# Layer-norm sums as identity products on TensorE, squares on GpSimd and VectorE, and a new order at the end of attention

**Trace summary.** How to read it: one execution, slowest core, us unless ns; L and a number is a source line. 1 busy time by engine, 2 the same in 40 slices (tenths; PEclk the granted TensorE clock), 3 DMA queues, 4 the chain that set the end, 5 groups by cost and what they waited for, 6 DMA issues and landing times.

```text
span 368.7 us, 6780 instructions
## 1 busy us (share of the span) xinstructions
PE 231.7 (63%) x2452; PEld 194.9 (53%) x2452; DVE 273.5 (74%) x731; ACT 137.3 (37%) x464; POOL 188.2 (51%) x170
## 2 busy tenths in 40 slices
PE   0081889100588875877774564786877998999500
PEld 0071778000577774767664554685875766666200
DVE  0099773799788887974776967776897998988660
ACT  0111222100122322226571634229976665566300
POOL 1005070477777777777777777300008146938700
PEclk9999999755599998799596969699999999999955
DMA  9989993136993333333336363432069830000297
GB/s 134 171 297 160 184 238 84 43 110 155 297 301 106 108 104 100 100 100 103 100 101 153 104 159 101 115 59 60 12 140 229 193 62 0 3 1 2 57 214 184
DMA packets 60416, 45.58 MB, mean 124 GB/s; under 512 B 37920, under 2 KB 54176, under 8 KB 60000
## 3 DMA queue, kind: packets, MB, share of 16 engines
q1 hardware_dynamic: 52064, 25.94, 33.5%
q0 software_dynamic: 6144, 16.79, 15.0%
q10 hardware_dynamic: 2176, 2.43, 3.7%
HBM read 28.49 MB, written 16.65 MB: 122 GB/s over the span
## 4 chain that ended last, share of the span: by engine, by line
DVE 42%; PE 33%; POOL 8%; issue 7%; DMA 5%; ACTq 1%; ACT 1%; DVEq 0%
PE ps_q L882 9%; POOL ring L446 8%; DVE bn L636 5%; PE ps_t L882 5%; DMA bc1c<-in_bc 4%; DVE ring L742 3%; PE ps_t L979 3%; PE ps_t L941 3%; DVE bns L797 3%; DVE vpr L838 2%; DVE xn L742 2%; PE ps_s L1077 2%; DVE xn L777 2%; DVE qt L701 2%; DVE xn L688 2%
## 5 line engine op out<-in xcount | busy, mean ns | idle before, releaser
L446 POOL DMA_INDIRECT ring<-quads,idx x92 | 91.8, 998 | 40.6 <-issue 26.8
L534 ACT COPY xt<-ps_t 128x512 f32<-128x512 f32 (+1 forms) x80 | 40.0, 502 | 89.5 <-PE ps_t L941 83.6
L446 POOL DMA_INDIRECT xn<-quads,idx x36 | 35.9, 998 | 11.0 <-issue 10.7
L941 PE MATMUL ps_t<-kc,xn 128*128 128x128 f32 x100 | 19.1, 292 | 32.1 <-DVE xn L688 20.9
L882 PE MATMUL ps_q<-kvw,xt 128*128 128x128 f32 x256 | 38.6, 301 | 0.0
L882 PE MATMUL ps_q<-comb,xt 128*128 128x228 f32 x128 | 32.7, 382 | 8.1 <-DVE vpr L703 8.0
L882 PEld LDWEIGHTS ps_q<-kvw,xt 128*128 128x128 f32 x256 | 36.1, 218 | 0.1
L742 DVE TENSOR_TENSOR ring<-ring,wt 128x512 f32<-128x512 f32 x46 | 29.6, 685 | 4.0 <-DMA ring<-quads,idx 4.0
L941 PE MATMUL ps_t<-kc,ring 128*128 128x128 f32 x92 | 18.4, 335 | 22.1 <-DVE ring L746 21.9
L941 PEld LDWEIGHTS ps_t<-kc,xn 128*128 128x128 f32 x100 | 13.6, 151 | 34.5 <-DVE xn L688 21.1
L458 POOL TENSOR_TENSOR qt<-xr,st 128x1024 f32<-128x1024 f32 x4 | 9.3, 2362 | 43.4 <-DVE st L658 43.4
(11 more groups left out here) (198 smaller groups left out, 565.0 us busy)
## 6 DMA issues: line engine op xcount, KB each, us to landing
quads<-xn SPq DMA_DIRECT2D x12, 512.0 KB, 8.2
xr<-in_x SPq DMA_DIRECT2D x4, 1024.0 KB, 16.4
x_dram<-xr SPq DMA_DIRECT2D x16, 256.0 KB, 4.4
vpr<-in_rel_bias SPq DMA_DIRECT2D x1, 2048.0 KB, 7.9
vpr<-x_dram SPq DMA_DIRECT2D x8, 256.0 KB, 5.0
vpr<-x_dram SPq DMA_DIRECT2D x2, 1024.0 KB, 10.1
out<-vpr SPq DMA_DIRECT2D x16, 128.0 KB, 2.5
out<-vpr ACTq DMA_DIRECT2D x2, 1024.0 KB, 8.9
```

Source lines behind the costliest of these rows:

```text
L446: nc.gpsimd.indirect_dma_start(to[:, k].rearrange("p q f -> p (q f)"), None, quads[h].rearrange("(t c) f -> t (c f)", c=2), bass.IndirectO ...
L534: nc.scalar.copy(xt[:, n % 2, 0:k].rearrange("p k c -> p (k c)"), ps_t[:, t % 2, 0:k * P]).then_inc(t_free, 1)
L941: ins = nc.tensor.transpose(o[:, P * k:P * k + P], row, ident)
```

**Timings so far.**

| | us |
|---|---|
| median of 3 runs | 369.41 |
| profiled execution, its own time | 370.56 |
| span of its profile | 368.7 |
| DVE busy in the span | 273.5 (74%) |
| PE busy | 231.7 (63%) |
| POOL busy | 188.2 (51%) |
| ACT busy | 137.3 (37%) |
| first statistics instruction on DVE | starts at 17.78 |
| square root of the first variance on ACT (L482) | starts at 31.52 |
| first transpose of normalised rows on PE (L941) | starts at 38.46 |
| last residual of attention on DVE (L785) | starts at 280.34 |
| second normalisation of images 2, 3 on DVE (L792) | starts at 295.55 |

**Task.**

```python
def _ln_c(v, eps=1e-06):
    m = jnp.mean(v, axis=1, keepdims=True)
    s = jnp.var(v, axis=1, keepdims=True)
    return (v - m) / jnp.sqrt(s + eps)
def _ln_t(v, eps=1e-05):                       # the same over the last axis of the tokens
    ...
x = x + _L0_conv_ref(_ln_c(x), ...)            # q, 5x5 conv -> offsets -> bilinear sampling -> k, v; attention
t = _to_tokens(x)                              # (B, 4096, 64): the normalised axis is x's axis 1 again
t = t + _L0_ffn_ref(_ln_t(t), W, V, gamma, beta)
# _L0_ffn_ref: Wx = x W^T, batch norm over all rows, then 1024 steps y = sigmoid(wx_t + y V^T) along each row
x = _from_tokens(t, x)
```

**Patch.** The input of images 0, 1 is loaded in four parts of 16 rows. Their first sums, and the second sums of images 2, 3, are made by products of the identity with 8 rows x 64 columns (512 columns) added up in PSUM: once for the values and once for their squares. VectorE adds the eight parts of the result and forms mean and variance. The squares of units 0 to 2 of images 2, 3 are made by GpSimd, those of the last unit and of images 0, 1 by VectorE. The centring of W moves from the setup to a place after the first positions. In the end of attention exponentials, turns, residuals and statistics stand in another order, and some of the warming products are gone. Images 0, 1 keep `bn_stats` for the second statistics, images 2, 3 for the first.

```diff
@@ -84,13 +84,13 @@
         if last:
             steps.append(("project",) + last.pop())
 
-    steps += [("bn1", 0), ("stats1", 0), ("norm1", 0, 0)]
+    steps += [("stats1", 0), ("norm1", 0, 0)]
     for g in range(NG):
         rows("a", g)
         if g % 4 == 0 and g // 4 < 2:
             steps.append(("norm1", 0, g // 4 + 1))
     flush()
-    steps += [("conv", 0), ("positions", 0), ("bn1", 1), ("stats1", 1)] + [("norm1", 1, c) for c in range(4)]
+    steps += [("conv", 0), ("positions", 0), ("centre_w",), ("bn1", 1), ("stats1", 1)] + [("norm1", 1, c) for c in range(4)]
     sample(1)
     k = 0
     for i in range(NG):
@@ -124,13 +124,12 @@
               ("values", 1, 4), ("values", 1, 5), ("bn2", 0, 1), ("normalise", u), ("exp0", u + 1),
               ("turn", u), ("exp1", u + 1), ("scores", u + 2), ("softmax", u + 2), ("bn2", 0, 2),
               ("mix", u), ("values", 1, 6), ("values", 1, 7), ("normalise", u + 1), ("residual", u), ("exp0", u + 2),
-              ("turn", u + 1), ("exp1", u + 2), ("scores", u + 3), ("softmax", u + 3), ("bn2", 0, 3),
-              ("mix", u + 1), ("normalise", u + 2), ("residual", u + 1), ("exp0", u + 3),
-              ("variance2", 0), ("turn", u + 2), ("exp1", u + 3), ("deviation2", 0),
-              ("mix", u + 2), ("normalise", u + 3, 0), ("residual", u + 2), ("normalise", u + 3, 1),
-              ("inverse2", 0), ("turn", u + 3),
-              ("mix", u + 3), ("residual", u + 3)]
-    steps += [("bn2", 1, part) for part in range(4)] + [("variance2", 1)]
+              ("turn", u + 1), ("exp1", u + 2), ("scores", u + 3), ("softmax", u + 3),
+              ("mix", u + 1), ("normalise", u + 2), ("residual", u + 1), ("exp0", u + 3), ("exp1", u + 3),
+              ("turn", u + 2), ("sums", u), ("root_table",), ("normalise", u + 3, 0), ("bn2", 0, 3),
+              ("normalise", u + 3, 1), ("mix", u + 2), ("residual", u + 2), ("turn", u + 3), ("sums", u + 1),
+              ("variance2", 0), ("deviation2", 0), ("mix", u + 3), ("residual", u + 3), ("square2",), ("inverse2", 0),
+              ("sums", u + 2), ("sums", u + 3), ("variance2", 1)]
     for g in range(8):
         rows("n", g)
     flush()
@@ -322,7 +325,10 @@
         Q_ALL = len(q_use)
         FC = 8
 
-        N_WEIGHTS, N_LATE = 11, 7
+        N_WEIGHTS, N_LATE = 10, 7
+
+        sums = [ps_s[:, 0, :], ps_s[:, 1, :]]
+        squares = [xn[:, 0], qt2[:, TOKENS:].rearrange("p (a f) -> p a f", a=N)]
 
         def product_done(engine, g):
 
@@ -349,16 +355,19 @@
 
         @block.sync
         def _(sp):
-            for b in range(2):
-                sp.dma_start(xr[N * b:N * b + N, 0], x[b].rearrange("a e f -> e a f")).then_inc(x_in[b], 16)
+            for c in range(4):
+                rows = slice(16 * c, 16 * c + 16)
+                for b in range(2):
+                    sp.dma_start(xr[N * b:N * b + N, 0, rows],
+                                 x[b, rows].rearrange("a e f -> e a f")).then_inc(x_part[c], 16)
             sp.dma_start(wc1s, wc1.rearrange("o c y x -> o c (y x)")).then_inc(w_in, 16)
-            for s in range(2):
-                sp.wait_ge(x_in[s], 16)
+            for c in range(4):
+                sp.wait_ge(x_part[c], 32)
             sp.dma_start(kc[:, P:], consts[:, P:]).then_inc(late_in, 16)
             sp.dma_start(vbias, rel.rearrange("u o a w -> (u o a w)").partition_broadcast(P)).then_inc(bias_in, 16)
             sp.dma_start(bor[:], bo.partition_broadcast(P)).then_inc(late_in, 16)
             for s in range(2):
-                sp.dma_start(xr[N * s:N * s + N, 1], x[2 + s].rearrange("a e f -> e a f")).then_inc(x_in[2 + s], 16)
+                sp.dma_start(xr[N * s:N * s + N, 1], x[2 + s].rearrange("a e f -> e a f")).then_inc(x_in[s], 16)
 
 
             for h in range(2):
@@ -451,6 +460,12 @@
                 nc.gpsimd.tensor_tensor(x2n[h], x2n[h], bor[:].unsqueeze(1).to_broadcast([P, N, N]),
                                         ALU.add).then_inc(bo_added, 1)
 
+            for u in range(NU, 2 * NU - 1):
+                pool.wait_ge(s_full, 2 * NU)
+                pool.wait_ge(y_free, u + 1)
+                rows = slice(16 * (u - NU), 16 * (u - NU) + 16)
+                nc.gpsimd.tensor_tensor(squares[1][:, rows], xr[:, 1, rows], xr[:, 1, rows],
+                                        ALU.mult).then_inc(squared_early, 1)
             pool.wait_ge(mean_ready, 2 * 2 + 2)
             for c in range(4):
                 fs = slice(FC * c, FC * c + FC)
@@ -482,8 +497,9 @@
                 nc.scalar.activation(st[:, n % 2, 6], st[:, n % 2, 4], ACT.Sqrt).then_inc(std_ready, 1)
 
 
+            act.dma_start(kc[:, 0:P], consts[:, 0:P]).then_inc(id_in, 16)
             loads = [
-                (kc[:, 0:P], consts[:, 0:P]), (wc2t[:], wc2.rearrange("t o -> o t")),
+                (wc2t[:], wc2.rearrange("t o -> o t")),
                 (wq2[:, 0, :], wq), (wq2[:, 1, :], wq),
                 (wkv2[0:N, 0, :], wk), (wkv2[0:N, 1, :], wk), (wkv2[N:P, 0, :], wv), (wkv2[N:P, 1, :], wv),
                 (bqc[:], bq.unsqueeze(1)), (bc1c[:], bc1.unsqueeze(1)),
@@ -511,7 +527,6 @@
             nc.scalar.copy(wo_bd[:], ps_t[:, 0, 192:320])
             nc.scalar.copy(v_bd[:], ps_t[:, 0, 320:448]).then_inc(t_free, 1)
             act.wait_ge(t_full, 2)
-            nc.scalar.copy(w_bd[:], ps_t[:, 1, 0:P])
             nc.scalar.copy(i50[:, N:QW], ps_t[0:N, 1, P:P + T50]).then_inc(t_free, 1)
             act.wait_ge(t_full, 3)
             for s in range(2):
@@ -539,6 +554,11 @@
                     product_done(act, g)
                     nc.scalar.copy(product_rows(g), product_bank(g)[:, :, 0:256]).then_inc(wx_copied, 1)
 
+            def copy_w():
+                t = t_use["centre_w",]
+                act.wait_ge(t_full, t + 1)
+                nc.scalar.copy(w_bd[:], ps_t[:, t % 2, 0:P]).then_inc(t_free, 1)
+
             def offsets(h):
                 t = t_use["conv", h]
                 act.wait_ge(t_full, t + 1)
@@ -579,7 +599,10 @@
                     nc.scalar.copy(pt[:, u % 2, 4 * n:4 * n + 4].rearrange("p k c -> p (k c)"),
                                    ps_t[:, t % 2, :]).then_inc(t_free, 1)
 
-            part = {"rows": copy_rows, "project": copy_product, "conv": offsets, "values": copy_values, "exp0": lambda u: exponentials(u, 0), "exp1": lambda u: exponentials(u, 1),
+            def root_table():
+                nc.scalar.activation(spare, spare, ACT.Sqrt)
+
+            part = {"root_table": root_table, "rows": copy_rows, "centre_w": copy_w, "project": copy_product, "conv": offsets, "values": copy_values, "exp0": lambda u: exponentials(u, 0), "exp1": lambda u: exponentials(u, 1),
                     "turn": copy_probs, "stats1": lambda h: deviation(h) if h else None, "deviation2": lambda h: deviation(2 + h)}
             for step in STEPS:
                 if step[0] in part:
@@ -625,7 +648,7 @@
             def bn1(h):
 
                 for s in range(2):
-                    dve.wait_ge(x_in[2 * h + s], 16)
+                    dve.wait_ge(x_in[s], 16)
                 for f in range(N // 2):
                     nc.vector.bn_stats(bn6[:, f, :], xr[:, h, :, f])
 
@@ -653,16 +676,41 @@
                                         ALU.add).then_inc(var_ready, 1)
                 nc.vector.tensor_scalar(st[:, n % 2, 5], m, 0.5, None, ALU.mult).then_inc(mean_ready, 1)
 
+            def square(h, rows):
+
+                nc.vector.tensor_tensor(squares[h][:, rows], xr[:, h, rows], xr[:, h, rows], ALU.mult).then_inc(squared, 1)
+
+            def square_last():
+                dve.wait_ge(y_free, 2 * NU)
+                square(1, slice(48, N))
+
+            def variance_of_sums(n):
+
+                m, d, v, q = st[:, n % 2, 0], st[:, n % 2, 1], st[:, n % 2, 2], st[:, n % 2, 3]
+                for k, (total, to) in enumerate(zip(sums, (m, v))):
+                    dve.wait_ge(sums_full, n // 2 * 2 + k + 1)
+                    ins = nc.vector.tensor_reduce(to, total.rearrange("p (a f) -> p f a", f=N), AX.X, ALU.add)
+                    ins.then_inc(sums_read, 1)
+                dve.wait_ge(sums_read, n // 2 * 2 + 2)
+                nc.vector.tensor_scalar(st[:, n % 2, 5], m, 1.0 / N, None, ALU.mult).then_inc(mean_ready, 1)
+                link(nc.vector.scalar_tensor_tensor(d, m, 1.0 / (N * N), m, ALU.mult, ALU.mult))
+                link(nc.vector.scalar_tensor_tensor(q, v, 1.0 / N, d, ALU.mult, ALU.subtract))
+                nc.vector.tensor_scalar(st[:, n % 2, 4], q, 0.0, (LN1_EPS, LN1_EPS, LN2_EPS, LN2_EPS)[n],
+                                        ALU.max, ALU.add).then_inc(var_ready, 1)
+
             def inverse(n):
                 dve.wait_ge(std_ready, n + 1)
                 nc.vector.reciprocal(st[:, n % 2, 7], st[:, n % 2, 6]).then_inc(mean_ready, 1)
                 dve.wait_ge(mean_ready, 2 * n + 2)
 
             def setup():
+                dve.wait_ge(id_in, 16)
                 dve.wait_ge(w_in, 16 * N_WEIGHTS)
```

(74 more changed lines are left out.)

**Outcome.** The edit cost 1.2% of the run time.

The changed kernel took 374.87 us (median of 4 runs, 373.43 to 376.10) beside 369.88 us for the kernel before (4 runs, 369.32 to 370.62): ratio 1.0123, 95% interval 1.0096 to 1.0151. It is slower by some 5 us, where 2.5 to 3 us had been forecast. The four runs stand in pairs, 373.43 and 373.74 us with a mean granted TensorE clock of 0.869, 375.99 and 376.10 us with 0.856, and the profile is of one of the slower pair: 375.99 us, with a span of 374.1 us.

The account below looks back on a forecast made before the run. Several things were taken to bound the opening, DVE's 64 statistics instructions and PE's weight setup; then GpSimd's gathers, then serial PE work at attention's end. 369.4 - 3.5 + 7 = 372.9, shaded to 372.4 us, range 368.3 to 375.8.

Parts of the forecast that it names:

- DVE's 11.6 us of statistics are replaced by serial work on TensorE: Attention's end: 11.56 us of statistics leave DVE; four units' identity products take about 15 us, serial on PE.
- The first two units delay the last mix by 3.5 us: Attention's end: products of the first two units stand ahead of two mixes, delaying the last mix by about 3.5 us.
- The second normalisation 7 us later: Attention's end: serial products, product groups and queued root start the second normalisation near 302.7 us against 295.55, 7 us later.
- The 0.5 us taken off the sum for products that hide in TensorE's waits: Whole kernel: sum of 372.9 us shaded to 372.4, as some products may hide in PE's waits.
- The opening gains 3.5 us: Up to the first normalised rows: earlier square root (29 to 31 us, not 31.5) and quicker DVE subtraction gain 3.5 us together.
- the other term, DVE's subtraction without GpSimd beside it: Opening: GpSimd's subtraction ends before DVE's first, which then takes 1.2 us alone instead of 2.69 us.
- The gathers carry the gain and hide the centring of W: GpSimd's gather stream, without a gap to 226 us, passes on the opening's 3.5 us unchanged and hides W's moved centring.
- What follows the second normalisation is the same: After the second normalisation starts: DVE's normalisation and 16 statistics are the same as before.
- the main way to the other side: Opening: sums fill PE's idle waits, setup's small products run on warm PE; gain 6 us, total 367; faster given 0.22.

**Why the direction was right and three steps were not.**

**The main cause of the measured 5 us is ScalarE's late square root at the end of a serial order.** The identity products for images 2 and 3 run on TensorE ahead of the eight product groups of images 0 and 1, and ScalarE's square root of images 2 and 3 stands behind all copies of those groups. With attention's end put back as it was and the new opening kept, the kernel ran at 0.9942 of the time before, against 1.0123 for the whole change: the end alone costs 1.8%, 6.7 us. With all products kept and only that root moved ahead of the last seven copies of the groups it ran at 0.9950, 6.4 us less than the changed kernel. The traces show 5.1 us of this where the root acts: from the first group to the batch-norm aggregate 22.1 us instead of 27.2. With half of the identity products left out it ran at 1.0031, 3.4 us less, but only 0.9 us of that lies behind the last mix of attention.

**DVE's 11.6 us of statistics are replaced by serial work on TensorE.** Right. A unit's four products take 3.44 us (two start 1.72 us after the two before), where 3.7 had been estimated from warming products of 128 columns. The two last units took 7.07 us after the last mix (forecast 7.4), the eight groups 10.8 us to the end of their last copy (forecast 10.6, though they took 11.2 from start to end in the kernel before), root and reciprocal 0.9 us (0.9).

**The first two units delay the last mix by 3.5 us.** This step failed, and its size came out by luck. From the last gather to the last mix it took 48.52 us instead of 45.30, 3.2 more, but the products, net of what the new order saved, were hardly a part of it. With GpSimd's squares left out and all products kept, the stretch from the last unit's maximum to the last mix took 13.24 us, against 12.96 in the kernel before and 15.26 in the changed one: 0.3 us for the products and the new order together, 2.0 us for the squares. One normalising instruction of DVE, which takes 0.69 us alone, took 2.39 us beside a square on GpSimd and held up the last turn (the transposes ahead of the last mix). The prediction put nothing for GpSimd's squares. A further 1.3 us was a half clock on TensorE between 252 and 260 us (granted 0.57), which cannot be put down to the new end: it is missing in the traces of three of the variants that keep the new end (the root of images 2, 3 moved; the opening's root moved; half of the products left out) and stands, shorter, in the one with the old end and the new opening (granted 0.80). It also stands in the two other variants with the new end (0.57 and 0.79). Why the clock falls there in some executions stays open. What the new order and the fewer warming products do on their own was not tried.

The Trainium skill ("SBUF — State Buffer", "Who interferes with whom") says that a DVE instruction with two SBUF inputs and a GpSimd instruction that reads SBUF exclude each other for the length of an instruction. This trace agrees: 2.39 us is the rest of the square's 1.89 us and 0.5 to 0.7 us of its own. With half of the products left out, and with the opening's root moved, it came out the other way round: DVE's instruction took 0.69 us and the square 2.44.

**The second normalisation 7 us later.** The term was 0.7 us too large: 6.3 us (3.2 before the last mix and 3.1 behind it), once the opening's gain is taken out. The 3.1 us are the forecast's own mechanism, the 3.2 us are not. The 0.5 us taken off the sum for products that hide in TensorE's waits pointed the right way: net of the new order the first two units' products cost 0.3 us and not 3.5, but the squares and the clock took their place.

**The opening gains 3.5 us.** This step failed in its size. The prediction had the queue right: root behind the copies of the weight setup, setup behind the sums. It took the sums to be through near 21 us, the variance to be known near 23 and the square root to come at 29 to 31 us instead of 31.5. The sums were through at 22.3 us, the variance near 26.0 (a small DVE instruction took 2.35 us beside GpSimd's first subtraction), and the root came at 31.53 against 31.52. The products pushed the weight setup back by 2.1 us (its 50 tap records start at 22.93 instead of 20.83 us and take 6.16 us both times), so the variance waited 5.5 us for the root. Only the other term, DVE's subtraction without GpSimd beside it, came in: 1.23 us for 2.69. The first gather moved by 1.55 us, and the kernel with the new opening alone gained 2.1 us. With the root moved ahead of the wait for the tap products and their copies, the root ran at 26.83 us, the first gather came at 61.8 instead of 66.70 us, and the kernel at 0.9950 of the time before.

**The gathers carry the gain and hide the centring of W.** Right: 1.55 us at the first gather, 2.0 at the last, and the moved centring (1 us of DVE at 69 us) cost nothing that can be seen. The stream ends at 234.7 us in the kernel before, not at 226 as the prediction read.

**What follows the second normalisation is the same.** This step failed. From there to the batch-norm aggregate it took 15.62 us instead of 14.16. TensorE stood idle for 2.7 us before the ninth product group, the first of images 2 and 3, where 28 warming products (made only to keep it busy) had run in the kernel before, and then had a granted clock of 0.51 for about 6 us: 2.1 us a group instead of 1.24. With 11 warming products in the gap the clock stayed at 1.00 and the stretch took 14.16 us again; the gain in total time, 0.3%, is too small for the runs to show. The Trainium skill ("TensorE: Matmul & The Clock Gate", Part 1) tells of the same two levels, half rate for an idle TensorE and full rate for a busy one, and these two stretches agree.

So 372.4 us was forecast for 374.87: the gain of the opening was taken 1.4 to 2 us too high, the clock's 1.5 us was missing and 0.5 us had been shaded off, while 0.7 us at the end was counted too much. That the forecast lies this close is in part luck, as 3.3 us of the end's 6.3 came from GpSimd's square and a fall of the clock, to which it gave nothing.

**What to carry to other kernels.**

Moving a reduction from a busy engine to another pays only if the other engine has nothing later waiting in its queue: here 11.6 us left DVE, and DVE then stood idle for 8.4 of the 15.4 us before its second normalisation (284.5 to 299.9 us), while TensorE finished 7 us of sums and did 10.8 us of groups one after the other. When a result comes earlier, look for the next instruction that uses it and where that stands in its engine's queue; twice in this kernel a 0.3 us square root behind other copies swallowed the gain, and moving one step ahead of them gave 6.4 us each time, of which the traces show 5.1 and 4.9 us where the root acts. The two moves were not tried together. Before a difference between two traces is put down to an edit, compare a stretch that both kernels have in common: here one such stretch differed by 1.3 us with the clock alone. An engine that looks free (GpSimd here) can still stretch the critical engine's instructions, and a gap of 2.7 us opened on TensorE can cost its clock for what follows.

**What the runs showed of the hardware that had not been expected.**

- Small DVE instructions stretched to GpSimd's length: a `tensor_scalar` on 128 x 64 elements took 2.32 us (0.20 us elsewhere) and a `scalar_tensor_tensor` 2.42 us (0.22) beside GpSimd's normalisation pieces of 2.3 us, while 16 `bn_stats` took 2.78 us beside one of GpSimd's squares (in the run with half of the products) and 2.79 us with the squares left out. In the opening a `scalar_tensor_tensor` of the same size took 2.35 us beside GpSimd's subtraction of 2.35 us.
- 25 tap products of two columns took 6.16 us both in the kernel before, where TensorE had stood idle until 19.7 us, and in the changed kernel, straight after 16 us of products. The granted clock was 1.00 when they began in both, so the earlier work did not make them faster; a faster setup on a busy TensorE had been the main way to the other side.
- After 2.7 us of idle time TensorE's granted clock fell to 0.51 for about 6 us, although it had been busy for 26.4 of the 28.4 us before, at 1.00. The fall came in all four traces with this gap, but not with the same length: the stretch from the second normalisation to the aggregate took 15.62, 15.54, 14.72 and 14.35 us, against 14.16 with the gap filled.
- The same instructions in the same order had a granted clock of 0.57 between 252 and 260 us in one execution and 1.00 in another, which moved what came after by 1.3 us.
